# Who makes the top-k masks: six of ten on GpSimd and four on ScalarE, where it was eight and two, and shift rows issued ahead of a group's last mask

**Profile.** How to read it: one execution, slowest core, us unless ns; L and a number is a source line. 1 busy time by engine, 2 the same in 40 slices (tenths; PEclk the granted TensorE clock), 3 DMA queues, 4 the chain that set the end, 5 groups by cost and what they waited for, 6 DMA issues and landing times. The chain is left out here.

```text
span 40310.6 us, 614016 instructions
## 1 busy us (share of the span) xinstructions
PE 27108.1 (67%) x190808; PEld 12212.7 (30%) x190809; DVE 28327.6 (70%) x143544; ACT 22973.2 (57%) x28833; POOL 29043.0 (72%) x8112
## 2 busy tenths in 40 slices
PE   4547676666767667767357677777766777674399
PEld 4533232222323223333123233333332333231122
DVE  5657777777777777777667777777777777775611
ACT  1126676666767667766147576676665677663111
POOL 0019898887989889989049799999887899893000
PEclk7778888888888888888578888888888888886555
DMA  0010000000000000000110000000000000001100
GB/s 36 8 51 5 5 5 4 4 4 4 5 5 5 5 4 5 5 5 5 51 49 5 4 5 5 5 5 5 5 4 4 5 5 5 4 5 42 54 10 6
DMA packets 133118, 454.22 MB, mean 11 GB/s; under 512 B 29244, under 2 KB 85444, under 8 KB 111240
## 3 DMA queue, kind: packets, MB, share of 16 engines
q1 hardware_dynamic: 129256, 410.72, 3.0%
HBM read 244.71 MB, written 165.93 MB: 10 GB/s over the span
## 5 line engine op out<-in xcount | busy, mean ns | idle before, releaser
L227 POOL TENSOR_SCALAR Z<-S,M 128x3136 uint8<-128x3136 f32 (+1 forms) x2560 | 27776.2, 10858 | 3040.0 <-PE banks L331 1566.8
L505 DVE MAX8 C<-S 128x8 f32<-128x112 f32 x89600 | 18926.4, 267 | 5649.5 <-ACT S L416 4731.4
L416 ACT COPY S<-banks 128x896 f32<-128x896 f32 (+1 forms) x12800 | 10267.6, 821 | 4207.1 <-DVE C L505 2113.7
L446 ACT ACTIVATE W<-banks 128x1024 f32<-128x1024 f32 (+1 forms) x9524 | 9792.7, 1029 | 2418.9 <-PE banks L331 2356.6
L284 PE MATMUL banks<-K,Q 96*128 96x448 bf16 x22400 | 6636.9, 374 | 3350.3 <-ACT S L416 1904.3
L322 PE MATMUL banks<-Q,K 99*128 99x512 bf16 (+2 forms) x22550 | 6575.4, 377 | 2202.5 <-ACT S L416 1652.1
L367 PE MATMUL banks<-W,V 128*32 128x512 f32 (+1 forms) x45100 | 7008.6, 599 | 109.0 <-ACT W L449 79.0
L331 PE MATMUL banks<-NEG,Z 128*128 128x128 bf16 (+3 forms) x64350 | 6388.8, 225 | 0.0
L331 PEld LDWEIGHTS banks<-NEG,Z 128*128 128x128 fp8e4 (+1 forms) x64350 | 5183.4, 102 | 2143.1 <-issue 423.2
L322 PEld LDWEIGHTS banks<-Q,K 99*128 99x128 bf16 (+1 forms) x22550 | 1709.8, 101 | 7054.7 <-ACT S L416 3699.2
L331 PE MATMUL banks<-NEG,ZA 128*128 128x128 bf16 (+1 forms) x16100 | 3636.4, 226 | 0.0
(11 more groups left out here) (204 smaller groups left out, 22330.1 us busy)
## 6 DMA issues: line engine op xcount, KB each, us to landing
q<-ln_o SPq DMA_DIRECT2D x20, 1568.0 KB, 5.1
ln_x<-y SPq DMA_DIRECT2D x16, 1568.0 KB, 6.0
K<-k_parts SPq DMA_DIRECT2D x130, 147.0 KB
Q<-q_parts SPq DMA_DIRECT2D x130, 147.0 KB
q_parts<-pj_parts SPq DMA_DIRECT2D x24, 784.0 KB, 4.7
k_parts<-pj_parts SPq DMA_DIRECT2D x24, 784.0 KB, 7.8
V<-v_rows SPq DMA_DIRECT2D x130, 112.5 KB, 7.4
v_rows<-pj_vt SPq DMA_DIRECT2D x8, 1800.0 KB, 11.8
```

The costliest lines, as they stand in the source:

```text
L227: pool.tensor_scalar(mask_at(tile)[0:rows, :].bitcast(U8), m.S[0:rows, slot(tile), :], m.M8[0:rows, side(i), t, 31:32], ONE, ALU.is_lt, AL ...
L416: act.copy(m.S[0:rows, slot(tile), at:at + CW * w].rearrange("p (a n) -> p a n", a=w), m.AB[0:rows, pair(score_at[a]):pair(score_at[a]) + ...
L446: ins = act.activation(m.W[:, e % 4, 0:n_banks, :], m.AB[:, b:b + n_banks, :], ACT.Exp)
L505: ins = dve.max(m.C[0:rows, tile % 2, TOP_AT + k:RANKED:CHUNKS], m.S[0:rows, slot(tile), CHUNK * k:CHUNK * k + CHUNK])
```

**Timings so far.**

| | us |
|---|---|
| median of 3 runs | 40325.48 (40321.85 to 40326.12) |
| the profiled execution, its own time | 40312.3 |
| its span, first to last instruction | 40310.6 |
| mean granted TensorE clock | 0.802 |

**Task.**

```python
scores = jnp.einsum('bhqd,bhkd->bhqk', q, kk) * scale
vals, idx = jax.lax.top_k(scores, k)          # k = 32
w = jax.nn.softmax(vals, axis=-1)
vg = jnp.take_along_axis(v[:, :, None, :, :], idx[..., None], axis=3)
out = jnp.einsum('bhqk,bhqkd->bhqd', w, vg)
```

**Modification.** In each ten tiles GpSimd now makes six masks and ScalarE four, in the pattern P A P A P P A P A P; before it was P P A P P P P A P P. A head of 25 tiles thus has 15 masks on GpSimd and 10 on ScalarE, where it had 20 and 5. The sizes of the buffers follow from `MAKERS`: `Z` has six buffers of one byte an element where it had eight, `ZA` four of two bytes where it had two. On GpSimd `shift_parts` of a group now comes ahead of the mask of the group's last tile, where GpSimd makes that mask. Nothing is added to the work.

```diff
-MAKERS = "PPAPPPPAPP"
+MAKERS = "PAPAPPAPAP"
...
             for i in range(n):
                 for t in range(NT):
+                    if t % 4 == 3 or t == NT - 1:
+                        shift_parts(i, t // 4)
                     if maker(NT * i + t) == "P":
                         mask(NT * i + t)
-                    if t % 4 == 3 or t == NT - 1:
-                        shift_parts(i, t // 4)
                     if t == 14:
                         value_rows(i + 1)
```

**Outcome.** Change in run time: -9.2%.

The changed kernel takes 36632.1 us (median of 4, 36625.18 to 36641.42) against 40325.37 us: a ratio of 0.9084, 95% interval 0.9069 to 0.9100. The forecast was 37500 us, from 36000 to 39200. Its profiled span is 36634.4 us, 3676 us less than before; its mean granted clock is 0.836.

The account below looks back on a forecast made before the run. GpSimd was taken to bound the kernel at 229.4 us a head. Heads 2995 us less, block ends 416 more and searches 260 less make 2839 us off 40312: 37473, said as 37500 us, range 36000 to 39200.

Parts of the forecast that it names:

- GpSimd was the bound, and its load falls to 175 us: Attention heads: GpSimd sets the pace at 229.4 us; five masks fewer, 54.3 us, leave it 175 us, no longer longest.
- ScalarE and TensorE come next: Attention heads: this pair, going through one list three works apart, is late next, with 184 and 178 us busy.
- 206 us a head: New head length, between 192 and 218 us; 128 heads each 229.4 - 206 us shorter, 2995 us less.
- pace of 173 us: Head time of ScalarE and TensorE with nothing in their way, from 1381 matmuls a head and two mask-free stretches.
- Blocks, 416 us more: Ends and starts of 16 attention blocks: 45 us each beside the heads where it was 19, so 416 us more.
- Searches, 260 us less: Searches of doubtful tiles: ScalarE runs on meanwhile, saving 4 us at each of about 65 stops; bounds 0 and 500.
- The move of the shift rows at nothing, but needed for slack: GpSimd's order in a group: waits at L302 priced at nothing; the move keeps about 7 us of slack.
- rival 4: TensorE's clock in heads stays low from twice as many stops; at 0.65, 4200 us more than before, 44500 us; chance 0.05.
- Rival 1: ScalarE and TensorE run freer in heads, 192 to 200 us; at 196 us, 36200 us in all; chance 0.18.

Follow-up runs that it names:

- the run with quarter masks: Changed kernel, but ScalarE's masks cover only the first 784 of 3136 keys, the rest left unmasked: 34279.49 us, 0.8501.
- the halves: Against the kernel with only the makers changed, ScalarE makes each mask in two halves of 1568 keys, placed apart: 36073.99 us, 0.8948.

**Why the prediction was right, and where it was off.**

The time moved the way that was forecast and lies in the stated range, for the stated reason. But the forecast's own outcome, 36850 to 38400 us with heads of 201 to 213 us, to which it gave 0.55, did not come: 36632 us and 199.2 us a head lie under both.

*GpSimd was the bound, and its load falls to 175 us.* Right: heads of 229.6 us with the load kept and the order changed, 197 and 208 us with 17 and 18 masks, and down to 175.3 us when ScalarE's share was made cheap.

*ScalarE and TensorE come next.* Right. ScalarE has 182 us busy against 184 forecast, TensorE 175 against 178. GpSimd's speed (half of the keys) doesn't come into a head, and VectorE's work fits into the 177 us of the run with quarter masks. One sign came out the other way: ScalarE's waits for L331 were to go up, and over the whole run they fell from 2356.6 to 1774.8 us; it is TensorE that waits longer, for ScalarE's copies ahead of L322 (1652.1 us before, 2563.4 now).

*206 us a head.* The direction and the mechanism were right, the size of one term was off: 3.5 us for each of ten masks on top of a pace of 173 us. Measured, it is (199.2 - 173) / 10 = 2.6 us, if the pace of 173 us is taken as it stands. I took 2 us of idle time for each; TensorE stands for 17.2 us behind the ten, 1.7 us each. I took 1.5 us lost to the lower clock for each, 15 in all; TensorE is busy for 20.4 us of a head at half clock, with 89 matmuls that at the rate of the rest of the head (1287 in 154.1 us) would take 10.7 us, so it is 9.7 us in all. I had read both from the worst of the masks and rounded down too little. The pace of 173 us itself comes from 34 us of the trace; no run holds the pair without masks, and 3.8 us for a doubled mask says that the price of one depends on where it stands. This term gives 128 x 6.8 = 870 us, and the changed kernel's profiled time lies 37473 - 36636 = 837 us under the sum. The next two terms were off by some 440 and 500 us in opposite directions; that they nearly cancel is luck.

*Blocks, 416 us more.* Wrong: a block beside its eight heads takes 23.4 us and took 25.1, so it is 27 us less over 16 blocks. The part at the end was well counted (31.7 us from VectorE's last tile to the next block, 35 forecast). But I added 10 us for the start, and from a block's start to its first V1 copy it is 139 us, from the last copy to VectorE's last tile 52 us: 191 us, 8 less than the head that they make up. And the 19 us that I held against it was only GpSimd's wait at a start, not all that a block cost before.

*Searches, 260 us less.* Wrong in sign: a head with one search was 26.1 us longer before and is 29.6 us longer now; over all heads a search cost 26.2 us and costs 28.6, some 235 us more for 99. I counted that ScalarE runs on, and left out that the search waits for masks. What VectorE waits ahead of a search is in the row of L575 (us, times), where before it was 1053.3 and 344.7 us, 1398 in all:

```profile
  issue: 470.8, 80
  POOL Z L227: 135.2, 18
  ACT ZA L425: 25.5, 6
```

Before, these waits cost nothing, because GpSimd worked through them: a search with its rebuild keeps VectorE for 26.6 us, and that is about what it cost. Now they are on the path, 631 us in all, 6.4 us a search. 26.6 + 6.4 = 33.0 us, of which 28.6 is paid, so some 4.4 us are made up again, near the 4 us net that I had counted; the missing term is the wait. With only the makers changed the waits are shorter, 527 us against 631:

```profile
  issue: 400.4, 84
  ACT ZA L425: 65.1, 10
  POOL Z L227: 61.8, 10
```

*The move of the shift rows at nothing, but needed for slack.* The price was nearly right, the reason wrong. Without the move no head stalls at L302, so I had counted the slack too small. What it does is to put the group's last mask 1.64 us back, and a search waits for just that mask: the 104 us above are about the 80 us (by the ratios) to 90 us (by the medians) between the two kernels. The run with only the order changed agrees: VectorE's waits ahead of a search rise there from 1398 to 1845 us, and the kernel is 120 us slower. That this is the whole of it is not shown: with the move, heads are 0.2 to 0.3 us longer in both pairs and a block's end 2 to 3 us shorter.

*The clock (rival 4).* The granted clock rose to 0.93 to 0.96 in a head, over the 0.88 to 0.93 forecast: the time at half clock fell from 52.1 to 21.2 us a head, so the long stalls had cost more of it than the short stops do. By the Trainium skill's rule on brief, frequent idling ("TensorE: Matmul & The Clock Gate", A second HAM failure mode) time would be lost here, and it is, 9.7 us a head; the halves, with shorter stops, lose 3.4. The prediction's reading that the stages outside attention are granted 0.5 to 0.6 holds for those between and behind the two layers; the first three slices of the earlier trace rows, ahead of them, have 0.7.

*Rival 1* (192 to 200 us a head) named the measured length; its reason, that order and clock recover, holds for the clock. Its sign, ScalarE idle for under 10 us a head, did not come: it is idle for 17 us. What stays open is what makes up TensorE's 24.6 us of idle time a head, which is the same with masks whole, in halves and in quarters.

**What to carry to other kernels.**

When one engine runs without a gap, its own work is the time of the stage and moving work away is worth that work (three masks fewer of 10.86 us took a head from 229.4 to 197 us), until the next pair of engines takes over; price that pair by its pace where nothing disturbs it, plus what each added long instruction stops. A long instruction in the midst of a fine-grained exchange costs about its own time or more (2.6 us for a mask of 2.8, 3.8 us for one added behind another). Cutting it in two gave back here over half of what the slow clock had cost, and none of the idle time; cutting further gave nothing. Before a third engine is given a share, look at how its instruction runs beside the others, not alone.

**What the runs showed of the hardware.**

VectorE's tensor_scalar over 128 x 3136 numbers, fp32 in SBUF to fp8 in SBUF, takes 1.83 to 1.85 us alone and up to 11.8 us beside GpSimd: it ends 1.64 to 1.65 us after the end of the GpSimd mask that was running when it began, in 879 of 880 cases. Where VectorE was first, GpSimd's mask took 12.44 us in place of 10.86. The Trainium skill states this in "SBUF — State Buffer" (Who interferes with whom): VectorE's two-port modes and GpSimd take one shared pair of ports for a whole instruction, and the other blocks. The runs agree, in both directions. VectorE's MAX8, 0.267 us on average before and after, shows nothing of the kind, and neither does ScalarE's mask (2.92 us before, 2.93 after).

TensorE's clock fell to the lower level behind short stops as well as behind those of 13 us. In the heads without a search of the changed kernel the clock fell during or within 2.5 us after 321 of the 325 stops of 2.0 to 2.6 us, and 8 of the 455 stops of 0.5 to 1.5 us. In the halves, whose longest stop is 1.8 us, it fell with 143 of 1040 stops of over 0.5 us, and a head was granted 0.98 on average.
